# Down projection of slice pairs in seven block products instead of eight, in a mixture-of-experts kernel

**Profiler page.** How to read it: one execution, slowest core, us unless ns; L and a number is a source line. 1 busy time by engine, 2 the same in 40 slices (tenths; PEclk the granted TensorE clock), 3 DMA queues, 4 the chain that set the end, 5 groups by cost and what they waited for, 6 DMA issues and landing times.

```text
span 2178.1 us, 27766 instructions
## 1 busy us (share of the span) xinstructions
PE 2167.4 (100%) x9528; PEld 1790.1 (82%) x9528; DVE 1450.9 (67%) x2373; ACT 1185.4 (54%) x2190; POOL 0.2 (0%) x4
## 2 busy tenths in 40 slices
PE   9999999999999999999999999999999999999999
PEld 7888888888888888888888888888888888888887
DVE  8887657666667666665676567665666566765557
ACT  6656555554555555555555555555555555545454
POOL 0000000000000000000000000000000000000000
PEclk9999999999999999999999999999999999999999
DMA  5444932574355724484356634483257435572200
GB/s 215 170 185 159 372 127 108 193 291 172 147 193 185 295 91 166 151 297 164 139 193 235 239 132 173 160 316 127 100 193 291 172 147 192 194 281 89 97 30 39
DMA packets 65789, 393.21 MB, mean 181 GB/s; under 512 B 7472, under 2 KB 7472, under 8 KB 52784
## 3 DMA queue, kind: packets, MB, share of 16 engines
q1 hardware_dynamic: 65504, 390.92, 48.0%
q10 hardware_dynamic: 144, 0.52, 0.1%
HBM read 263.49 MB, written 130.02 MB: 181 GB/s over the span
## 4 chain that ended last, share of the span: by engine, by line
PE 96%; DMA 1%; DVE 1%; ACT 1%; issue 0%; DVEq 0%; ACTq 0%
PE gu_ps L328 20%; PE gu_ps L330 20%; PE gu_ps L329 20%; PE down_ps L337 12%; PE down_ps L339 12%; PE down_ps L338 12%; DMA w_scratch<-split 1%; ACT xop L437 0%; DMA stage<-w 0%; DVE w_lo L508 0%; ACT gu_ps L467 0%; ACT h L501 0%; DVE h_lo L508 0%; DVE u L584 0%; DVE h L626 0%
## 5 line engine op out<-in xcount | busy, mean ns | idle before, releaser
L328 PE MATMUL gu_ps<-xop,w_hi 128*128 128x512 f32 x2016 | 786.9, 390 | 4.2 <-ACT gu_ps L467 1.6
L329 PE MATMUL gu_ps<-xop,w_lo 128*128 128x512 f32 x2016 | 785.4, 390 | 0.0
L330 PE MATMUL gu_ps<-xop,w_hi 128*128 128x512 f32 x2016 | 785.4, 390 | 0.0
L612 DVE TENSOR_TENSOR u<-p_sb,gu_ps 128x512 f32<-128x512 f32 x288 | 198.1, 688 | 646.2 <-PE gu_ps L330 645.5
L501 ACT ACTIVATE h<-gu_ps 128x512 f32<-128x512 f32 x288 | 172.3, 598 | 539.9 <-PE gu_ps L330 539.9
L328 PEld LDWEIGHTS gu_ps<-xop,w_hi 128*128 128x128 f32 x2016 | 378.6, 188 | 88.3 <-ACT gu_ps L467 4.5
L337 PE MATMUL down_ps<-h_hi,w_hi 128*128 128x512 f32 x1152 | 449.0, 390 | 1.4 <-DVE work L595 0.7
L339 PE MATMUL down_ps<-h_lo,w_hi 128*128 128x512 f32 x1152 | 448.8, 390 | 0.0
L338 PE MATMUL down_ps<-h_hi,w_lo 128*128 128x512 f32 x1152 | 448.8, 390 | 0.0
L330 PEld LDWEIGHTS gu_ps<-xop,w_hi 128*128 128x128 f32 x2016 | 378.6, 188 | 78.4
L329 PEld LDWEIGHTS gu_ps<-xop,w_lo 128*128 128x128 f32 x2016 | 378.7, 188 | 77.5
(11 more groups left out here) (34 smaller groups left out, 528.5 us busy)
## 6 DMA issues: line engine op xcount, KB each, us to landing
xop<-x_scratch SPq DMA_DIRECT2D x32, 3584.0 KB, 14.0
w_scratch<-split SPq DMA_DIRECT2D x128, 576.0 KB, 4.6
w_hi<-w_scratch SPq DMA_DIRECT2D x64, 576.0 KB, 6.9
w_lo<-w_scratch SPq DMA_DIRECT2D x64, 576.0 KB, 8.6
acc_scratch<-out_acc SPq DMA_DIRECT2D x32, 1024.0 KB, 6.6
out_acc<-acc_scratch SPq DMA_DIRECT2D x32, 1024.0 KB
stage<-w SPq DMA_DIRECT2D x72, 384.0 KB, 3.6
x_scratch<-xop SPq DMA_DIRECT2D x4, 3584.0 KB, 13.6
```

The costliest lines, as they stand in the source:

```text
L328: nc.tensor.matmul(out, w_hi[:, s, c], xop[:, x, b, 0], start=first, stop=False, skip_group_check=True)
L329: nc.tensor.matmul(out, w_lo[:, s, c], xop[:, x, b, 0], start=False, stop=False, skip_group_check=True)
L330: return nc.tensor.matmul(out, w_hi[:, s, c], xop[:, x, b, 1], start=False, stop=True, skip_group_check=True)
L612: nc.vector.tensor_tensor(u2[:, n % 2], p7_sb[:], gu_ps[:, BY, :], ALU.add).then_inc(u2_done, 1)
```

**Starting point.**

- time, median of 3 runs: 2179.35 us
- profiled execution, its own time: 2179.86 us
- its span in the trace: 2178.1 us
- TensorE matmul (PE) busy: 2167.4 us, 9,528 instructions
- VectorE (DVE) busy: 1450.9 us, 67%
- ScalarE (ACT) busy: 1185.4 us, 54%
- GpSimd (POOL) busy: 0.2 us, 4 instructions
- moved by DMA: 393.21 MB, mean 181 GB/s
- granted TensorE clock: 1.00 over the whole span

**Task.**

```python
expert_outs = einsum('ebsf,efd->ebsd', silu(einsum('bsd,edf->ebsf', h, Wg)) * einsum('bsd,edf->ebsf', h, Wu), Wd)
expert_output = einsum('be,ebsd->bsd', gating_probs, expert_outs)
shared = einsum('bsf,fd->bsd', silu(h @ Sg) * (h @ Su), Sd)
sg = shared_gate_prob[:, :, None]
return x + (1.0 - sg) * expert_output + sg * shared        # h = x, all float32
```

**Modification.** For the units 72 to 279 the down projections of two neighbouring slices (both token blocks, both halves of the output) are taken together as a 2x2 by 2x2 block product in seven products. Four of them (1, 5, 6, 3) go through one PSUM bank in a chain: after each, VectorE adds the bank's contents to a sum in SBUF. The other three gather in PSUM banks of their own over the four slice pairs of an expert, and the sums are combined after the expert. The operands are h1 and h2 of the two units and four sums of them; ScalarE rounds each of the seven, GpSimd makes the low parts. The first 72 and the last eight units keep the plain down projection. Units are now ordered by token pair: all nine experts for one pair, then the next pair. So the split tokens and the output sums stay in SBUF, and the split weights are made once, in the first 72 units, stored, and loaded again for every later unit. In those 72 units GpSimd makes the low parts of the weights (VectorE in the first two).

```diff
-S1, S2, S3, S4, A11, A12, A22, D1, D2, A21 = range(10)
+S1, S2, S3, S4, A11, A12, A22, A21 = range(8)
+E11, E12, E22, E21 = range(4, 8)
+HB11, HT1, HB21, HB22, HT3, HT2, HT4 = range(7)
+DOWN = {1: (E11, HB11), 2: (E12, HB21), 3: (S4, HB22), 4: (E22, HT4), 5: (S1, HT1), 6: (S2, HT2), 7: (S3, HT3)}
+CHAIN = (1, 5, 6, 3)
...
+    NS = NE * NF
+    NU = NP * NS
+    FIRST, END = NS, NU - NF
+    PAIRS = NF // 2
+    def seven(n):
+        return FIRST <= n < END
...
-        w_hi = sb("w_hi", [P, NF, NOPER * P], F32R)
-        w_lo = sb("w_lo", [P, NF, NOPER * P], F32R)
+        gu_w = sb("gu_w", [P, 4, 2, NOPER * P], F32R)
+        dn_w = sb("dn_w", [P, 2, 2, 8 * P], F32R)
+        hop = sb("hop", [P, 7, 2, TB], F32R)
+        hsum = sb("hsum", [P, 4, TB])
+        acc = sb("acc", [P, 2, 2, K, TB])
...
+            def load_gu(n):                                   # SyncE, from unit 72 on, every unit
+                sp.wait_ge(p_done[3], n - 3)
+                sp.dma_start(gu_w[:, n % 4]..., gu_scratch[n % NS]).then_inc(gu_landed[n % 4], 16)
+            def load_dn(q):                                   # every second unit
...
+            def down_product(p, j):                           # TensorE
+                a, o = DOWN[p]
+                pe.wait_ge(olo_done[o], j + 1)
+                if p in CHAIN:
+                    out, first = bank(CH), p == 1
+                    if p == 1:
+                        pe.wait_ge(read_done[3], j)
+                    else:
+                        pe.wait_ge(read_done[CHAIN.index(p) - 1], j + 1)
+                else:
+                    out, first = bank({2: QB2, 7: QB7, 4: QB4}[p]), i == 0
...
+                nc.tensor.matmul(out, dn_w[:, s, 0, c], hop[:, o, 0], start=first, stop=False, skip_group_check=True)
+                nc.tensor.matmul(out, dn_w[:, s, 1, c], hop[:, o, 0], start=False, stop=False, skip_group_check=True)
+                nc.tensor.matmul(out, dn_w[:, s, 0, c], hop[:, o, 1], start=False, stop=True,
+                                 skip_group_check=True).then_inc(q_done[p], 1)
...
+# order in TensorE, even unit: p1, P4 of the pair before, p7, p6, P1, p2, p5, p4, P5, p3
+#                   odd unit:  p1, P2, p7, p6, P6, p2, p5, p4, P7, P3, p3
...
+        @block.gpsimd
+            def rest(o, j):
+                pool.wait_ge(ohi_done[o], j + 1)
+                subtract(hop[:, o, 1], made_of(o, j), hop[:, o, 0].bitcast(F32), olo_done[o])
...
+                if 0 < n < NS - 1:
+                    subtract(gu_w[:, k % 4, 1, RAWS], stage[:, k % 2, RAWS], gu_w[:, k % 4, 0, RAWS].bitcast(F32), wlo_pool)
+                    subtract(gu_w[:, k % 4, 1, SUMS], stage[:, k % 2, SUMS], gu_w[:, k % 4, 0, SUMS].bitcast(F32), wlo_pool)
...
+                if seven(m):
+                    if n % 2 == 0:
+                        rest(HB21, j); rest(HB22, j); rest(HT2, j); rest(HT3, j)
+                    else:
+                        rest(HB11, j); rest(HT1, j)
+                if n % 2 == 1 and seven(n - 2):
+                    rest(HT4, (n - 2 - FIRST) // 2)
...
+            def sum_h(o, j):                                  # VectorE
+                a, b = {HT1: (h2[:, 0], h1[:, 0]), HT3: (h2[:, 1], h2[:, 0]), HT2: (h2[:, 1], made_of(HT1, j)),
+                        HT4: (h1[:, 1], made_of(HT2, j))}[o]
+                minus(made_of(o, j), a, b, hsum_done[o])
+            def read_chain(i, j):
+                dve.wait_ge(q_done[CHAIN[i]], j + 1)
+                if j % PAIRS == 0:
+                    nc.vector.tensor_copy(sums_of(i, x), bank(CH)).then_inc(read_done[i], 1)
+                else:
+                    nc.vector.tensor_tensor(sums_of(i, x), sums_of(i, x), bank(CH), ALU.add).then_inc(read_done[i], 1)
...
# VectorE's order in a unit n from 72 on
+                if seven(m):
+                    if n % 2 == 0:
+                        sum_h(HT3, j); sum_h(HT2, j); sum_h(HT4, j)
+                    else:
+                        sum_h(HT1, j)
...
+                if seven(n - LAG):
+                    read_chain(2 if n % 2 else 0, q)
                 add_u2(n)
...
                     add_u1(n)
                     multiply(0, n)
...
+                if seven(n - LAG):
+                    read_chain(3 if n % 2 else 1, q)
+                multiply(1, n)
```

More of the change, by code:

```diff
@@ L140, in moe_program, with whole @@
         RAWS = slice(4 * P, NOPER * P)
[L142 to L149, removed]
+        DRAWS = slice(4 * P, 8 * P)
+        TOKENS = {B11: (0, 0), B21: (0, 1), B22: (1, 1), NX: (1, 0)}
+        SUM_ORDER = (T3, T1, T2, T4)
+        def whole(p, o):
             if o in SUM_ORDER:
[L155 to L159, removed]
@@ L163, in moe_program @@
[L163 to L168, removed]
+                return work[:, 0] if p == 0 and o == T4 else xsum[:, SUM_ORDER.index(o) % 2]
@@ L177, in lo_count @@
[L177 to L193, removed]
@@ L196, in moe_program, with hi_count, lo_count, split_down @@
[L196 to L199, removed]
+        def hi_count(p, o):
+            order = tuple(HI_STEPS.values()) if p else HI_FIRST
+            return NX * p + order.index(o) + 1
+        def lo_count(p, o):
+            order = tuple(LO_STEPS.values()) if p else LO_FIRST
+            return NX * p + order.index(o) + 1
+        def split_down(n):
+            if n >= NS:
+                return None
+            f = n % NF
+            if n == 1 or f >= 3 and f % 2 == 1 or f == 0 and n > 0:
+                return n // 2
+            return None
@@ new lines, in made_of, with wait_made, closing @@
+        def made_of(o, j):
+            if o in hsum_done:
+                return hsum[:, tuple(hsum_done).index(o)]
+            return {HB11: h1[:, 0], HB21: h1[:, 1], HB22: h2[:, 1]}[o]
+        def wait_made(eng, o, j):
+            if o in hsum_done:
+                eng.wait_ge(hsum_done[o], j + 1)
+            else:
+                n = FIRST + 2 * j + (o != HB11)
+                eng.wait_ge(h_done[o == HB22], n + 1)
+        def closing(n, units):
+            last = n - units
+            if FIRST <= last < END and last % NF == NF - 1:
+                return (last - FIRST) // NF
+            return None
@@ L201, in _, with sums_of, bank, coef_of @@
+        def sums_of(i, x):
+            t, d = ((0, 0), (0, 1), (1, 1), (1, 0))[i]
+            return acc[:, x % 2, t, d]
+        CH, QB2, QB7, QB4 = ((0, 0), (0, 1), (1, 0), (1, 1))
+        def bank(b):
+            return down_ps[:, b[0], b[1], :]
+        def coef_of(x, t):
+            p, e = divmod(x, NE)
+            return coef[:, e * BATCH + (2 * p + t) * BPB:][:, :BPB]
         @block.sync
@@ L214, in load_whole @@
[L214 to L230, removed]
@@ new lines, in _ @@
+            for n in range(NU):
+                p, r = divmod(n, NS)
+                if n + 2 < NS:
+                    load_raw(n + 2)
+                if n % 2 == 0 and n // 2 + 1 < NH:
+                    load_draw(n // 2 + 1)
+                if n == 2:
+                    load_tokens(1, 0)
+                    load_tokens(1, 1)
+                if n < NS:
+                    store_gu(n)
+                if n % 2 == 0 and 2 <= n <= NS:
+                    store_dn(n // 2 - 1)
+                if NS <= n + 3 < NU:
+                    load_gu(n + 3)
+                if n % 2 == 0 and NS <= n < NU:
+                    load_dn(n // 2)
+                if p >= 1 and r == NF:
+                    for t in range(2):
+                        sp.wait_ge(acc_done[t], NE * p)
+                        sp.dma_start(out_dram[2 * (p - 1) + t], out_acc[:, (p - 1) % 2, t]).then_inc(stored, 16)
+                    if p + 1 < NP:
+                        sp.wait_ge(stored, 32 * p)
+                        load_tokens(p + 1, 0)
+                        load_tokens(p + 1, 1)
@@ L320, in _ @@
+            sp.wait_ge(acc_done[0], NE * NP)
+            sp.dma_start(out_dram[2 * NP - 2], out_acc[:, (NP - 1) % 2, 0]).then_inc(stored, 16)
+            for d in range(K):
+                sp.wait_ge(last_acc, d + 1)
+                sp.dma_start(out_dram[2 * NP - 1][:, d], out_acc[:, (NP - 1) % 2, 1, d]).then_inc(stored, 16)
             sp.wait_ge(stored, 16 * (2 * NP - 1 + K))
@@ L338, in down @@
-                nc.tensor.matmul(out, w_lo[:, s, c], h_hi[:, m % 2, t], start=False, stop=False)
-                return nc.tensor.matmul(out, w_hi[:, s, c], h_lo[:, m % 2, t], start=False, stop=(s == NF - 1))
-            def down_wait(t, m):
-                pe.wait_ge(hlo_done[t], m + 1)
-                if m % NF == 0 and m > 0:
-                    pe.wait_ge(scaled_done[t], m // NF)
-            def token_wait(n, o):
-                g, f = divmod(n, NF)
-                if f == 0 and g < NP:
-                    pe.wait_ge(xlo_done, lo_count(g, o))
+                first, last = m % NF == 0, m % NF == NF - 1
@@ new lines, in down @@
+                blk = ((E11, E21), (E12, E22))[m % 2][d]
+                c = slice(blk * P, (blk + 1) * P)
```

(275 more changed lines are left out.)

477 lines of the change are left out of this document (214 added, 263 removed).

**After the run.** The edit cost 13.1% of the run time.

With the change the kernel takes 2463.97 us (median of four runs, 2461.36 to 2469.26) against 2179.41 us: 1.131 times as long, 95% interval 1.129 to 1.133. It has 312 matmuls less and is 285 us slower. Some 70 us of that have gathered by the 72nd unit (its second silu starts at 621.4 us instead of 551.3), and 206 us more by the 280th.

A forecast was written before the change was run, and what follows sets the result against it. The prediction took TensorE to bound the kernel: 2179.4 - 70.6 (matmuls saved) + 21 (15 for TensorE waits in the first 72 units, 6 for start, closings and reloads) = 2130 us, between 2112 and 2270.

The forecast's parts named there:

- The saving in matmuls: Units 72 to 279, 104 pairs: 312 matmuls less at 0.2264 us, 70.6 us, all of it on the path.
- VectorE's added work: Per pair of units: 16 x 0.686 = 11.0 us plus about 1.3 us, 12.3 of 14.27 us; fits, but tight.
- The forecast's own way to the other side: GpSimd and two-SBUF-input VectorE operations exclude each other: 15.65 us a pair, about 2270 us; four chances in ten.
- GpSimd's 1.1 us: Estimated time of each 128x512 GpSimd operation, some 8.5 per pair; 1.6 times VectorE's row.
- forecast 15 us longer: First 72 units: TensorE waits, as two units there ask 16 us of VectorE in 15; 15 us added.
- The forecast load: VectorE in the first 72 units: four small weight sums a unit, 1.14 us, beside 4.9 us for closing each expert.

**Why the prediction was wrong.**

2130 us was forecast, at most 2270; 2463.97 us was measured. The main cause: GpSimd's subtractions that make the low parts of h hold up VectorE's operations with two SBUF inputs, and VectorE becomes the bound. With those GpSimd operations cut to 16 of 512 columns, all else the same, the kernel took 2184.5 us: 279.5 us are theirs.

The sum as the runs give it: 2179.4 - 70.6 (312 matmuls less) + 279.5 (low parts of h on GpSimd) + 60.0 (GpSimd's other work, 2184.52 - 2124.57) + 15.8 (what stays with all of GpSimd's work cut) = 2464.1 us. It closes by construction, since each term is the difference of two runs or, for the 15.8, of a run and the count of matmuls.

- **The saving in matmuls was right.** With all of GpSimd's operations cut to 16 columns the kernel took 2124.6 us, 15.8 over the 2108.8 that the count of matmuls gives; in its steady part TensorE was busy 760 of 760 us. So the 2130 us of the forecast were about right for a kernel in which GpSimd holds nothing up.
- **The step that failed: VectorE's added work, 12.3 us, fits into the 14.27 us of a pair of units.** (63 x 0.2264 is 14.26; the difference is of no weight.) The 12.3 us were added up from durations measured while GpSimd did nothing. With GpSimd's work cut, VectorE's came to 11.8 us a pair (627.7 of 760 us), so the count was good and the chain through one PSUM bank fits. Beside GpSimd the multiplies of h took 1.07 us instead of 0.69 and the sums of h 1.17 and 1.30; VectorE was busy 15.5 us a pair (1520.9 / 98), idle for 1.4, and a pair took 16.94 us. Whether a second bank for the chain would take away some of the 1.4 us wasn't tried.
- **The hand-over of the low parts to GpSimd bought nothing.** Seven subtractions are 7 x 0.686 = 4.8 us of VectorE. With them on GpSimd in full, VectorE was busy 3.0 us a pair longer than with them cut to 16 columns (15.5 against 667.3 of 760 us, 12.5 a pair) and had more gaps. With the seven back on VectorE the kernel took 2463.6 us.
- **The forecast's own way to the other side was the right one, priced too low.** It let GpSimd's operations and VectorE's with two SBUF inputs exclude each other: 8.5 x 1.1 + 6.3 = 15.65 us a pair, about 2270 us, with four chances in ten. The term that was off is GpSimd's 1.1 us: its subtraction took 1.28 us undisturbed and 1.36 and 1.68 us as means of the two groups. With 1.28 the same sum gives 17.2 us a pair, near the 16.94 measured. It also left out what GpSimd does in the first 72 units.
- **The first 72 units were forecast 15 us longer, for VectorE's own load.** With plain down products everywhere, and the same first 72 units, the kernel was 71 us longer than before. 60 us of that are GpSimd's low parts of the weights, as these go with its work cut: they hold up VectorE's multiplies there too (1.28 us in the mean), and TensorE also waits for them directly (19.1 us). The forecast load is what was left with GpSimd's work cut: TensorE then waited 10.6 us for the sums for u.
- **Order and reloading are not the cause, and the clock is not the main one.** With plain products and the same streaming, TensorE was full after the first 72 units. The granted clock's mean in the steady part (640 to 2300 us, pairs all through) was 0.96, with TensorE waiting about once a pair, and 1.00 with the low parts cut, where it hardly waited. Between its two levels, 2.4 and 1.2 GHz, a mean of 0.96 is about 8% of 1660 us at the lower one, at most some 65 us of TensorE's time (an estimate). What of that reached the total wasn't parted; with the low parts on VectorE the mean was 0.99, and the time was the same.

The Trainium skill, "SBUF — State Buffer", section "Who interferes with whom", calls the second SBUF port pair, which VectorE and GpSimd share, an exclusive lock, and its section "SBUF: two separate sides" names for it VectorE operations with two SBUF inputs, only against a GpSimd operation that reads SBUF. This case's traces agree: a multiply ended 0.55 us after the GpSimd addition beside it (1.66 us in all), one took 0.68 us beside a GpSimd fill, and operations with an input from PSUM took 0.67 to 0.69 us all through.

**What to carry to other kernels.**

Work moved from VectorE to GpSimd is not free where both read SBUF: count a two-input GpSimd operation as time in which VectorE gets on only with operations that take an input from PSUM (0.68 us here in all cases), and add up both before moving anything. Where VectorE has such work, put it beside GpSimd's operations; where most of it multiplies and adds two SBUF tensors, a hand-over may gain nothing, as here, unless GpSimd only writes. And a duration taken from a trace holds for the neighbours that it had there.

**What the runs showed of the hardware that was not expected.**

How complete the hold-up is: in the stretch shown VectorE's 128x512 operations of 0.69 us took up to 1.77 us, and 2.09 us beside a 128x1024 scaling on GpSimd. The order decides: an operation that VectorE had started first kept its 0.69 us. The granted clock fell to a mean of 0.95 to 0.97 in windows in which TensorE waited for VectorE about once a pair, and its matmul records grew from 0.390 to 0.400 us; with the low parts on VectorE TensorE waited more often still, and the mean was 0.99, so waiting alone doesn't tell how far it falls.
